# Selective scan in a hybrid block: B products of one token tile of four as TensorE matmuls with diagonals of B, the other three tiles shared out anew, and norms and mixes moved across two stage ends

### What does this kernel compute?

```python
x = x + attention(layernorm(x))
x = x + ffn(layernorm(x))
x = x + selective_ssm(layernorm(x))
x = x + ffn(layernorm(x))

def selective_ssm(x):                       # 1024 tokens, 256 -> 512 inner channels, 16 states
    xc = silu(causal_conv4(x @ x_proj_w.T) + conv_b)
    B, C = x @ B_proj_w.T, x @ C_proj_w.T   # 16 numbers each for every token
    delta = softplus(x @ dt_proj_w.T + dt_proj_b)
    A = -exp(A_log)
    for t in tokens:
        h = exp(delta[t, :, None] * A) * h + delta[t, :, None] * B[t, None, :] * xc[t, :, None]
        y[t] = (h * C[t]).sum(states) + D * xc[t]
    return y @ out_proj_w.T
```

### What does the change do?

The B products of the fourth token tile are no longer multiplied by an engine and turned: `diagonals` on GpSimd makes a 128 x 128 diagonal matrix of B for every state (8 instructions over the stage, 4 states each), and `spread` multiplies the turned delta * xc by it with four matmuls of 32 output rows, in place of one of its four transposes. ScalarE takes eight of the remaining products per quad of states from the eleventh spread on, and seven before; GpSimd takes the rest. GpSimd gets five more of the C products (`weigh`), among them most of those that VectorE had in the last two quads, while the very last step's goes to VectorE. `add` of the last batch waits for each of its four steps by itself. The statistics, roots, scaling and transposing of the scan's norm for the first half of the tokens, and the statistics of the second half, move into the end of the feed-forward stage before; the second half is scaled in the scan and turned behind the first `spread` instructions. The last two channel blocks of `mix` for the second half of the tokens, their additions to x, and the first half's statistics and roots of the last norm move from the last feed-forward stage into the scan's end. The blocks end without draining GpSimd.

```diff
-        block = ctx.enter_context(nc.Block())
+        block = ctx.enter_context(nc.Block(no_gpsimd_drain=True))
...
 # residual_ffn; ahead is the scan's norm in the first one, norm the norm begun by the scan in the second
         @block.gpsimd
...
+            if ahead is not None:
+                ahead.roots(nc, pool, 0)
         @block.vector
...
+                if ahead is not None and n == 1:
+                    dve.wait_ge(x_ready, 2)
+                    ahead.statistics(nc, dve, 0, x)
             dve.wait_ge(x_ready, 4)
+            if ahead is not None:
+                ahead.scale(nc, dve, 0, x)
+                ahead.statistics(nc, dve, 1, x)
         @block.scalar
...
+            if ahead is not None:
+                for c in range(CB):
+                    act.wait_ge(ahead.transposed, c + 1)
+                    nc.scalar.activation(xnT[:, c, 0:HALF], psX[1][:, c * HALF:(c + 1) * HALF], ACT.Copy)\
+                        .then_inc(ahead_copied, 1)
+                act.wait_ge(ahead_copied, CB)
         @block.tensor
...
+            if ahead is not None:
+                ahead.transpose(nc, pe, 0, const.ident, psX[1])
...
 # selective_scan
-    DVE_WEIGHS, FEWER, FEWER_AT = (2, 5), (5,), (1, 3, 5, 7, 9)
-    ACT_SCALES = tuple((t, s) for t in range(2) for s in range(QS))
-    POOL_SCALES = ((2, 0), (3, 0))
-
-    FIRST_ACT, FIRST_POOL, FIRST_DVE = tuple((0, s) for s in range(QS)), ((1, 0),), ((2, 0), (3, 0))
+    DVE_WEIGHS, FEWER, FEWER_AT = (2, 5), (5,), (1, 2, 3, 5, 6, 7, 9, 11, 13)
+    SCALED, BUSY = HT - 1, 11
+    ACT_SCALES = tuple((0, s) for s in range(QS)) + ((1, 0), (1, 1), (1, 2)), tuple((t, s) for t in range(2) for s in range(QS))
+    POOL_SCALES = ((2, 0), (1, 3)), ((2, 0),)
+
+    FIRST_ACT, FIRST_DVE = tuple((0, s) for s in range(QS)), ((1, 0), (2, 0))
...
-    on_dve = lambda n: member_of(n) in (FEWER if n // GU in FEWER_AT else DVE_WEIGHS)
+    on_dve = lambda n: member_of(n) in (FEWER if n // GU in FEWER_AT or n >= STEPS - 2 * GU else DVE_WEIGHS) \
+        or n == STEPS - 1
...
+            def diagonals(half, q):
+
+                states = slice(q * QS, (q + 1) * QS)
+                pool.wait_ge(bc_staged, 2 * half + 2)
+                if half == 1:
+                    pool.wait_ge(in_ready, GU * (QUADS + q + 1))
+                nc.gpsimd.tensor_tensor(b_diag[:, states, :], const.ident[:, :].unsqueeze(1).to_broadcast([P, QS, P]),
+                                        bT[:, half * HT + SCALED, states].unsqueeze(2).to_broadcast([P, QS, P]), ALU.mult)\
+                    .then_inc(diag_ready, 1)
...
-            for half in range(2):
-                norm.statistics(nc, dve, half, const.x)
-            for half in range(2):
-                norm.scale(nc, dve, half, const.x)
+            norm.scale(nc, dve, 1, const.x)
...
             dve.wait_ge(skipped, JOBS)
+            dve.wait_ge(added, 2)
+            next_norm.statistics(nc, dve, 0, const.x)
+            for pair in range(2, 4):
+                add_mixed(pair)
+            dve.wait_ge(added, 4)
...
+            def turn_xn(b):
+
+                if b == 0:
+                    pe.wait_ge(bc_staged, 2)
+                    pe.wait_ge(norm.xn_ready, 2 * HT)
...
 # spread
-                for t in range(HT):
-                    tr = nc.tensor.transpose(bank(psI, n % NI)[:, t * P:(t + 1) * P],
-                                             inT[:, m % 2, t, member, :, :].rearrange("p s c -> p (s c)"), const.ident[:, :])
-                tr.then_inc(in_ready, 1)
+                for t in range(SCALED):
+                    nc.tensor.transpose(bank(psI, n % NI)[:, t * P:(t + 1) * P],
+                                        inT[:, m % 2, t, member, :, :].rearrange("p s c -> p (s c)"), const.ident[:, :])
+                for s in range(QS):
+                    mm = nc.tensor.matmul(bank(psI, n % NI)[s * GC:(s + 1) * GC, SCALED * P:HALF],
+                                          dtxT[:, m // QUADS % 2, SCALED, member, :], b_diag[:, m % QUADS * QS + s, :],
+                                          start=True, stop=True)
+                mm.then_inc(in_ready, 1)
...
 # add
                 for g in range(4):
+                    if last:
+                        pe.wait_ge(pool_weighed, pool_count(4 * batch + g))
+                        pe.wait_ge(dve_weighed, dve_count(4 * batch + g))
...
+            for d in range(2, DB):
+                for t in range(HT):
+                    mix(1, d, t)
```

More of the change, by code:

```diff
@@ L68, with __init__ @@
 class Norm:
-    def __init__(self, st, exponent, xn=None):
+    def __init__(self, st, exponent):
         self.stats = st.sb("stats", [P, TT, 6])
@@ L211, in attention @@
         xnT = probs[0][:, :, :].rearrange("p (c h) t -> p c (h t)", c=CB)
-        norm = Norm(st, const.exponent, probs[1][:, :, :].rearrange("p h (u c) -> p (h u) c", c=D))
+        norm = Norm(st, const.exponent)
+        norm.xn = probs[1][:, :, :].rearrange("p h (u c) -> p (h u) c", c=D)
         latent = st.sb("latent", [P, T])
@@ L736, in _, with residual_ffn @@
             weigh(SPANS * STEPS - 1)
-def residual_ffn(nc, const, name, branchT, branch_w, last_out=None, stored=None, x_out=None, begun=0, begun_sum=None):
+def residual_ffn(nc, const, name, branchT, branch_w, xnT, last_out=None, stored=None, x_out=None, mixed_sum=None, norm=None,
+                 ahead=None):
     KB = branchT.shape[1]
@@ L749, in residual_ffn @@
         st = Stage(nc, ctx, name)
-        norm = Norm(st, const.exponent)
+        norm = Norm(st, const.exponent) if norm is None else norm
+        norm.xn = st.sb("xn", [P, TT, D])
         x = const.x
-        xnT = st.sb("xnT", [P, CB, T])
+        if ahead is not None:
+            ahead.xn = norm.xn
+            ahead_copied = st.sem("ahead_copied")
         s = st.sb("s", [P, HALF])
@@ L757, in residual_ffn @@
         g = st.sb("g", [P, HALF])
-        ps = [begun_sum if i == 1 and begun else st.ps(f"p{i}", [P, PAIR]) for i in range(4)]
-        halves = range(1 if begun else 0, 2)
+        ps = [mixed_sum if i == 1 and mixed_sum is not None else st.ps(f"p{i}", [P, PAIR]) for i in range(4)]
+        to_mix, to_norm = (range(2), range(2)) if mixed_sum is None else ((), range(1, 2))
         psX, psOut = ps[2:4], ps[0:2]
@@ L807, in _ @@
         def _(pool):
-            for h in range(2):
+            for h in to_norm:
                 norm.roots(nc, pool, h)
@@ L823, in _ @@
                                             recips[late, cols], ALU.mult).then_inc(divided, 1)
-            for h in range(2):
-                if h in halves:
-                    done = 2 * (h - halves[0])
+            for h in to_norm:
+                if h in to_mix:
                     for n in range(2):
-                        dve.wait_ge(mixed, done + n + 1)
+                        dve.wait_ge(mixed, 2 * h + n + 1)
                         tiles = x[:, h * HT + 2 * n:h * HT + 2 * n + 2, :]
                         nc.vector.tensor_tensor(tiles, tiles, two_tiles(ps[h], n), ALU.add).then_inc(added, 1)
-                    dve.wait_ge(added, done + 2)
+                    dve.wait_ge(added, 2 * h + 2)
                 norm.statistics(nc, dve, h, x)
@@ L887, in _ @@
                         .then_inc(moved, 1)
-            for h in halves:
+            for h in to_mix:
                 for t in range(HT):
@@ L892, in _ @@
                         pe.wait_ge(divided, t + 1)
-                    for c in range(begun, KB):
+                    for c in range(KB):
                         mm = nc.tensor.matmul(ps[h][:, t * D:(t + 1) * D],
                                               branchT[:, c, (h * HT + t) * P:(h * HT + t + 1) * P], branch_w[:, c, :],
-                                              start=c == 0, stop=c == KB - 1 and (not begun or t % 2 == 1))
+                                              start=c == 0, stop=c == KB - 1)
                     if t % 2 == 1:
@@ L899, in _ @@
             for n in range(2):
-                if n in halves:
-                    pe.wait_ge(added, 2 * (n - halves[0] + 1))
+                if n in to_mix:
+                    pe.wait_ge(added, 2 * (n + 1))
                 for t in range(HT):
@@ L934, in _, with selective_scan @@
                         mm.then_inc(out_ready, 1)
-def selective_scan(nc, const, y, dt_rows, c_rows, psW):
+            if ahead is not None:
+                ahead.transpose(nc, pe, 0, const.ident, psX[1])
+def selective_scan(nc, const, y, dt_rows, c_rows, psW, next_norm, xnT, norm):
     PAD = TAPS - 1
@@ L973, in pieces, with scale_count, scales_at @@
         return ((0, slice(0, 4)), (1, slice(4, GU))) if m % QUADS == 0 else ((None, slice(0, GU)),)
-    def scale_count(m, b, each, first):
+    items_of = lambda scales, m: scales[m >= BUSY]
+    def scale_count(m, b, scales, first):
         if m == 0:
             return first * (b + 1)
[L979 to L985, removed]
```

(96 more changed lines are left out.)

24 lines of the change are left out of this document (11 added, 13 removed).

### What does the profiler show before the change?

One profiled execution on the slowest core, in us unless ns is written; L12 is line 12 of the kernel. 1 busy time (PEld: TensorE's weight loads), 2 busy tenths in 40 slices (PEclk: granted clock), 3 DMA queues, 4 the chain that ended last, 5 costly groups with the idle time before them and its releaser, 6 DMA issues. The chain is left out here.

```text
span 541.2 us, 7131 instructions; the slowest of 8 cores (537.2 to 541.2 us)
## 1 busy us (share of the span) xinstructions
PE 434.9 (80%) x2308; PEld 179.0 (33%) x2308; DVE 438.4 (81%) x528; ACT 365.1 (67%) x710; POOL 245.8 (45%) x243
## 2 busy tenths in 40 slices
PE   2914889999999999989859788687696778786785
PEld 2500222222222222216334333343353345353443
DVE  4647988898898986338775879999999999999475
ACT  1310066777777877980716899999999998885051
POOL 3150100000310300001510589999999999997240
PEclk9975599999999999999988999998989989999699
DMA  8458375312203000000000764433131240000003
GB/s 196 132 155 203 128 172 126 78 19 67 71 11 79 6 22 20 9 16 0 0 1 19 107 150 98 97 82 65 52 79 35 64 97 2 2 1 1 0 0 78
DMA packets 31465, 34.33 MB, mean 63 GB/s; under 512 B 8196, under 2 KB 21749, under 8 KB 31429
## 3 DMA queue, kind: packets, MB, share of 16 engines
q1 hardware_dynamic: 31429, 33.89, 26.6%
HBM read 23.96 MB, written 7.50 MB: 58 GB/s over the span
## 5 line engine op out<-in xcount | busy, mean ns | idle before, releaser
L519 DVE TENSOR_REDUCE attn_maxima<-attn_p 128x1 f32<-128x1024 f32 x128 | 150.0, 1218 | 27.7 <-PE attn_p L686 25.6
L605 ACT ACTIVATE attn_probs<-attn_p 128x512 f32<-128x512 f32 x256 | 132.5, 627 | 30.9 <-PE attn_p L698 16.8
L1151 POOL TENSOR_TENSOR scan_hc<-scan_h,scan_cq 128x512 f32<-128x512 f32 x101 | 127.6, 1290 | 9.5 <-DVE scan_h L1235 4.8
L1552 PE MATMUL scan_in<-const_ident,scan_inT 128*128 128x128 f32 x512 | 81.8, 287 | 41.5 <-DVE scan_h L1235 38.0
L1386 ACT ACTIVATE scan_decay<-scan_dtq,const_a 128x512 f32<-128x512 f32 x120 | 86.3, 719 | 12.1 <-DVE scan_h L1235 11.5
L1552 PEld LDWEIGHTS scan_in<-const_ident,scan_inT 128*128 128x128 f32 x512 | 55.9, 142 | 99.3 <-DVE scan_h L1235 72.0
L1235 DVE TENSOR_TENSOR_SCAN scan_h<-scan_decay,scan_carry,scan_in 128x512 f32<-128x512 f32 x64 | 77.7, 1263 | 0.0
L1235 DVE TENSOR_TENSOR_SCAN scan_h<-scan_decay,scan_in 128x512 f32<-128x512 f32 x64 | 74.8, 1204 | 2.0 <-PE scan_in L1552 1.6
L684 PE MATMUL attn_p<-attn_k,attn_q_lo 64*128 64x512 bf16 x128 | 53.4, 419 | 22.4 <-DMA attn_k<-qk_parts 13.8
L712 PE MATMUL attn_p<-attn_probs,attn_v 128*32 128x512 f32 x512 | 68.2, 604 | 0.9 <-ACT attn_probs L605 0.8
L1125 POOL TENSOR_TENSOR scan_inT<-scan_dtxT,scan_bT 128x1024 f32<-128x1024 f32 (+1 forms) x38 | 61.3, 1615 | 15.0 <-ACT scan_bT L1353 13.8
(11 more groups left out here) (193 smaller groups left out, 575.7 us busy)
## 6 DMA issues: line engine op xcount, KB each, us to landing
scan_dtq<-dt_rows SPq DMA_DIRECT2D x32, 256.0 KB, 6.1
qk_parts<-attn_parts SPq DMA_DIRECT2D x16, 256.0 KB
attn_q_lo<-qk_parts SPq DMA_DIRECT2D x24, 128.0 KB, 3.4
attn_q_hi<-qk_parts SPq DMA_DIRECT2D x24, 128.0 KB, 4.2
attn_k<-qk_parts SPq DMA_DIRECT2D x24, 128.0 KB, 6.0
dt_rows<-scan_dt SPq DMA_DIRECT2D x8, 256.0 KB, 2.0
scan_cq<-c_rows SPq DMA_DIRECT2D x8, 192.0 KB, 8.1
const_x<-x SPq DMA_DIRECT2D x2, 512.0 KB, 5.0
```

The source lines that it names most:

```text
L519: nc.vector.tensor_reduce(maxima[i][:, c:c + 1], psM[m % 2][:, :], AX.X, ALU.max, negate=True)\
L605: nc.scalar.activation(probs[s % 2][:, h, :], psT[BANK[GH * s + h]], ACT.Exp, scale=SCALE)\
L1151: nc.gpsimd.tensor_tensor(hc[n % NHC][:, :], h[:, n % NH, :], cq[:, quad_of(n), span_of(chunk_of(n))], ALU.mult).then_inc(pool_weighed, 1)
L1552: tr = nc.tensor.transpose(bank(psI, n % NI)[:, t * P:(t + 1) * P], inT[:, m % 2, t, member, :, :].rearrange("p s c -> p (s c)"), const.id ...
```

### What were the times without the change?

| | before |
|---|---|
| median of 3 runs (lowest to highest) | 545.7 us (544.45 to 552.33) |
| the profiled execution's own time | 543.02 us |
| its span on the slowest core | 541.2 us (cores 537.2 to 541.2) |
| PE / DVE / ACT / POOL busy over the span | 434.9 / 438.4 / 365.1 / 245.8 us |
| first feed-forward stage's end (last instruction before the scan) | 279.0 us |
| first recurrence of the scan | 301.4 us |
| last `skip` of the scan | ends at 505.8 us |
| window 300 to 340: PE, DVE, ACT, POOL busy | 31.88, 35.32, 36.72, 33.95 us |
| window 340 to 380: the same | 30.07, 38.17, 38.34, 39.90 us |
| window 380 to 420 | 29.79, 38.56, 39.14, 39.55 us |
| window 420 to 460 | 32.22, 39.44, 36.53, 39.94 us |
| window 460 to 500 | 30.36, 40.00, 30.55, 36.68 us |
| granted TensorE clock in windows 300:500 and 500:515 | 0.96 to 1.00, and 0.66 |

### What happened to the run time?

Change in run time: +0.54%.

The changed kernel takes 546.82 us in the median of 8 runs (546.56 to 580.41) where the kernel before, in 8 runs, takes 545.08 us. The ratio is 1.0054 with a 95% interval of 1.0030 to 1.0078: a little slower, about 2.9 us, where a gain to 536.8 us was forecast. Runs in which one die ran at a lower clock are left out of the ratio.

What follows compares the result with a forecast made beforehand. VectorE was taken to set the scan's pace, busy 191 of 200 us. Gains of 3.3, 2.5, 1.5 and 3.6 us made 10.9, less 2 for waiting recurrences left 8.9, giving 536.8 us, range 530 to 544.

Steps and rivals of the forecast that it cites:

- the price put on TensorE's extra time: In the scan's `spread`: 0.15 to 0.45 us more per step against about 46 us idle, 2 us taken off for waits.
- VectorE's C products: In the scan: VectorE makes 22 C products in place of 27, at 0.66 us each, gaining 3.3 us.
- the start: At the scan's start: first projection at about 284.3 us in place of 286.9, as half the norm goes ahead; 2.5 us gained.
- the end: At the scan's end: about 1.5 us from the last step's weighing and `add`, 3.6 us behind the last `skip`.
- that 9.1: Last `skip` to end of last scaling: 9.1 us in place of 12.7, with eight mix passes at low clock taking 3.4.
- The way to a slower kernel that the prediction named: In the scan: small matmuls of 0.6 us or more make TensorE set the pace; 550 us; slower by over 2%: 0.06.

### Why was the prediction wrong?

**The main cause.** The changed kernel is 0.5% slower (ratio 1.0054, 1.0030 to 1.0078) because `spread`, the step in which TensorE puts a recurrence's input into its PSUM bank, became longer and VectorE waits for TensorE in the scan. Four small matmuls with diagonals of B in place of one transpose make a spread 0.84 us long instead of 0.44. With one transpose put back in their place (which leaves the fourth tile's own products out) and all else left as changed, it took 198.6 us from the first to the last recurrence in place of 206.7, and the kernel 540.0 us (ratio 0.9903). With 0.43 us per step added to TensorE in the kernel before, and nothing else, it took 208.7 us in place of 200.7 and the kernel 553.5 us. VectorE loses the time in two ways, both seen in the traces (medians of the cores): it waits for the spread itself, 6.0 us where it was 1.8, and it waits for ScalarE's xc and delta results, which are made from TensorE's projections, 8.7 us where it was 6.2. With the transpose put back the two waits are 2.6 and 6.0 us.

**What failed: the price put on TensorE's extra time.** The prediction set the added time against TensorE's idle time. It said that a spread grows by 0.15 to 0.45 us, 19 to 57 us in all against about 46 us in which TensorE was idle, and took off 2 us for recurrences that wait. The growth was 0.40 us, inside the range, 51 us in all. But the price was about 8 us, four times what was taken off. Idle time as a sum does not tell what can be added: it is not there in the steps where TensorE also adds up states, projects the next chunk or mixes the output. The recurrences share three PSUM banks, and TensorE takes its work in program order; when a mix and an `add` stand between two spreads, the queue runs late and VectorE stops. In the changed kernel, on its slowest core:

```profile
493.92 0.70 PE L1633 MATMUL y_product<-const_out_w,y 128*128 128x256 f32 x2
...
494.55 1.07 PE L1616 MATMUL scan_y_sum<-scan_hc,const_sel 128*32 128x512 f32 x8
...
495.55 0.55 PE L1592 MATMUL scan_in<-const_ident,scan_inT 128*128 128x128 f32 x3
...
496.02 0.43 PE L1595 MATMUL scan_in<-scan_b_diag,scan_dtxT 128*32 128x128 f32 x8
...
496.52 1.28 DVE L1266 TENSOR_TENSOR_SCAN scan_h<-scan_decay,scan_carry,scan_in 128x512 f32<-128x512 f32 x1 [1.18 <-PE scan_in L1595]
```

TensorE has no pause of its own from 493.9 to 496.4 save those between the kinds of instruction, and VectorE idles 1.18 us. In the whole scan VectorE's idle time rose from 7.8 to 14.8 us (medians of the cores), while its busy time fell from 192.9 to 192.1. On the slowest core the recurrences waited for a spread nine times in 128, and TensorE was still idle for 17 us of the scan's 207.

**A slow stretch of TensorE's clock reaches VectorE.** On the slowest core the granted clock was at half from 397.4 to 404.3 us, and there stands the longest wait of the scan:

```profile
403.31 0.90 PE L1592 MATMUL scan_in<-const_ident,scan_inT 128*128 128x128 f32 x3
...
404.67 2.33 DVE L1266 TENSOR_TENSOR_SCAN scan_h<-scan_decay,scan_in 128x512 f32<-128x512 f32 x2 [2.12 <-PE scan_in L1595]
```

The four cores whose clock stayed at 2.4 GHz from 390 to 405 us took 204.9 to 206.1 us from the first to the last recurrence; the other four, each with a slow stretch there, took 207.4 to 208.9. This is read from one run's cores and was not tried by an experiment; before the change the cores differ too (200.0 to 203.0 us).

**What was right, but small: VectorE's C products.** They were to bring 3.3 us. In all they went from 27 to 22, and to 21 between the first and the last recurrence, as one now stands behind the last. With TensorE's old time and the new shares the scan is 2.1 us shorter than before (200.7 to 198.6). The waits for the spread are still 0.85 us longer than before there, and two B products that VectorE makes at the scan's start take 2.99 us together (on most cores) where they took 2.14. That gain was bought with TensorE's 8 us.

**What failed too: the start.** Moving half of the norm ahead was to bring 2.5 us at the first projection, and the prediction let that reach the first recurrence whole. The first projection did come 2.2 us sooner after the first feed-forward stage's sum (12.8 to 10.6), but from there to the first recurrence it took 17.4 us in place of 14.7, because now the projections and not only the norm's transposes fell into the stretch at 1.2 GHz: four passes took 3.75 us that had taken 2.06. With filler matmuls in TensorE's idle time ahead of them the clock stayed at 2.4 GHz and that stretch took 14.6 us; from the stage's sum to the first recurrence it was then 25.4 us, 2.15 less than in the kernel before. The page "TensorE: Matmul & The Clock Gate" of the Trainium skill, in its Part 1, says that the slow clock is the default and activity releases it; the filler run agrees, on all eight cores.

**What was right in size, in part by luck: the end.** It was to bring 5.1 us (1.5 at the last step, 3.6 behind the last `skip`) and brought 4.3 by the medians of the cores: from the last recurrence to the last `skip` 4.7 us became 3.2, and on the slowest cores the stretch from the last `skip` to the end of the last norm's scaling fell from 12.7 to 8.9 us, forecast at 9.1. One term of that 9.1 came out by two errors that nearly cancel. The prediction had eight mix passes behind the last `skip` at the old low clock, 3.4 us. In fact TensorE ran at full clock there on all eight cores, at which eight passes are half of the 3.72 us that sixteen took; but it could start the sixteen only 0.85 us before that `skip` ended, so 2.9 us of them stood behind it. With the old products kept and the moves made, two late C products given to GpSimd among them, the kernel took 542.3 us (ratio 0.9931), so the moves are worth about 3.8 us of the total.

**The sum.** Forecast: 3.3 + 2.5 + 5.1 less 2, a gain of 8.9 us. Measured in the traces: 2.1 for the shares, nothing at the start (0.3 us lost), 4.3 at the end, less 8.1 for TensorE, a loss of 2.0 us; the ratio over the runs gives 2.9. The way to a slower kernel that the prediction named was small matmuls of 0.6 us or more, so dear that TensorE sets the pace and every step grows by 0.1 us or more, with 15 us lost. It had the right engine but not what happened: the matmuls took 0.43 us and the two pauses of the weight load around them 0.37 us, TensorE still waited 52 us for recurrences on the slowest core (110 before), and 8 us were lost at a few crowded places.

### What carries over to other kernels?

When work moves to an engine with idle time, don't compare the added time with the sum of that idle time: look at the densest stretches of its queue, and ask whether a consumer behind a few buffers can outlast them. Here 0.4 us per step that nearly fit on average cost 8 us. And look at TensorE's clock where a chain is shortened: work that comes sooner after an idle stretch may run at half speed and give the gain back, which some matmuls of filler prevented here.

### What did the runs show of the hardware?

Between the transposes (128 columns of weights) and the diagonal matmuls (32 columns) the trace of the changed kernel shows a pause of the weight load at each change: 0.17 us before the matmuls, and mostly 0.20 us before the next transposes. The pauses before the matmuls from 300 to 505 us, on the slowest core (us in all, times, longest):

```profile
PEld scan_in L1595 <- issue: 21.6, 125, 0.3
```

"TensorEngine Tiling (Array Packing)" of the Trainium skill, under Key Properties, states that a change of the tiling mode drains TensorE; the pauses agree with that. Three transposes begin 0.11 us apart and would end a quarter sooner than four; the four matmuls, whose passes overlap (a pass is 288 ns long in the mean, and eight take 0.42 us together), and the two changes took 0.51 us in place of the fourth transpose's 0.11. How much of this a placing with fewer changes would save was not tried.
